# Splitting the first loads, their conversion and the first projection of a four-layer graph network by contraction chunk, with 27 warm-up transposes

## Chip, cores and metric

The kernel runs on all eight cores of one Trainium2 chip. Each core works on 8 of the 64 graphs and nothing is exchanged between cores. The metric is the device time of the slowest core, in microseconds, as the median over several executions. The kernel before takes 225.68 us (three executions, 225.4 to 226.28).

## What is computed

The input is `x` (64 graphs, 128 nodes, 256 features) and an integer adjacency `adj`. Four layers follow each other:

```
L0: q,k,v = x Wq^T+bq, x Wk^T+bk, x Wv^T+bv      8 heads of 32
    P = softmax(where(adj==0, -16384, q k^T));  z = v;  4 times: z = 0.9 P z + 0.1 v
    x = layer_norm(x + z)
L1: one head, softmax((x Wq)(x Wk)^T/16, masked) (x Wv) Wo + bo, residual, layer norm
L2: 8 heads, softmax attention with biases, Wo, residual, layer norm
L3: per label 1..4 a mean over neighbours with that label, one dense layer, a GRU cell, layer norm
```

The change touches only the very first matrix product: `k = x Wk^T` of layer 0 for the first two graphs.

## The kernel before, in words

A core handles its 8 graphs as four pairs; `@1`, `@2`, `@3` behind a step's name are the second to fourth pair, a name without a suffix is the first pair. Nothing loops in the usual sense: each engine follows a hand-written list of steps (`ORDER`, lines 56 to 134), and every step waits on counting semaphores until the steps it depends on are finished. An engine never reorders its list. A step that waits holds up all that stands behind it in the same list.

Projections are computed as three float32r products. Each operand is split into a high part (a copy rounded to float32r, ScalarE) and a low part (the difference, VectorE); a product is hi*hi + lo*hi + hi*lo. So `xT` gives `xT_hi` (ScalarE, line 585) and `xT_lo` (VectorE, line 775) in the step `x0`, and each weight matrix gives `w_hi` (ScalarE, line 577) and `w_lo` (VectorE, line 751) in the step `split`. `xT` is stored as 128 partitions x 2 contraction chunks x 256 (two graphs of 128 nodes); a weight as 128 partitions x 2 chunks x 256 outputs. A projection (`project`, line 318) takes 12 matmuls of 128x256.

At the start these things happen:

- ScalarE's queue issues the loads of the first three weight matrices, wk, wq, wv of layer 0 (line 570, 256 KB each).
- SyncE's queue issues in the order `xt col bv adj xt@1 adj@1 xt@2 xt@3 ...` (line 131); `xt` is 256 KB per pair.
- TensorE runs 32 warm-up transposes of the identity (line 391), then `k0 q0 v0 k0@1` (12 matmuls each), then the first scores `s0 s0.1` (line 361). `k0` waits for the low part of the weights and of `xT`; `q0` for its weights; `v0` for its weights and for ScalarE's `k0`, because it reuses the memory bank that ScalarE empties there.
- ScalarE's list is `x0 split split.1 split.2 k0 x0@1 x0@2 x0@3 q0 k0@1 ...` (line 77): the three weight splits, then the emptying of the k0 bank, then the x parts of the other three pairs, and only then the emptying of the q0 bank, for which the first scores wait.
- VectorE's list is `x0 split cols split.1 split.2 x0@1 x0@2 v0 ...` (line 101).

Of the kernel before, what the change touches and what calls it, by code (L numbers as in the profile page):

```python
# [8 lines left out]
P = 128  # L9
# [16 lines left out]
WARM_UP = 32  # L26
# [104 lines left out]
        "xt col bv adj xt@1 adj@1 xt@2 xt@3 adj@2 adj@3 l1 x x@1 w.3 row x@2 x@3 w.4 w.5 adjt w.6 adjt@1 adjt@2",  # L131
# [36 lines left out]
def gnn_program(nc, x, xt, adj, adjt, weights, l1_weights, cols, rows, out):  # L168
    ctx = ExitStack()
    with ctx:  # L170
# [3 lines left out]
        def sem(name):  # L174
            return ctx.enter_context(nc.semaphore(name))
# [79 lines left out]
        l1_loaded = sem("l1_loaded")  # L255
        col_loaded, bv_loaded, row_loaded, row_once_loaded, stored = (
# [27 lines left out]
        def _(sp):  # L284
            def load_xt(it):
                sp.dma_start(pairs[it].xT[:], xt[it]).then_inc(pairs[it].xt_loaded, 16)

            for step, part, it in periods("sync"):
                if step == "xt":
                    load_xt(it)  # L290
# [26 lines left out]
        def _(pe):  # L317
# [70 lines left out]

            pe.wait_ge(eye, 1)
            for _ in range(WARM_UP):  # L390
                nc.tensor.transpose(pairs[SPARE].A[:, 0:P], ident[:], ident[:])
            for step, part, it in periods("tensor"):
                p, mine = pairs[it], done["tensor"][it]

                if step == "k0":
                    weights_ready("k0")
                    pe.wait_ge(*finished(it, "vector", "x0"))
                    if it == SPARE:
                        pe.wait_ge(*finished(0, "vector", "l1w"))
                    project(p.A, [("k0", p.xT_hi, p.xT_lo)]).then_inc(mine, 1)  # L400
                if step == "q0":
                    weights_ready("q0")
                    pe.wait_ge(*finished(it, "vector", "x0"))
                    if it == SPARE:
                        pe.wait_ge(*finished(0, "vector", "l1w"))
                    project(p.B, [("q0", p.xT_hi, p.xT_lo)]).then_inc(mine, 1)
# [160 lines left out]
        def _(act):  # L567
            for j in range(3):
                i = SLOT[GROUPS[j][0]]
                act.dma_start(w_in[:, i:i + 1], weights[:, i:i + 1]).then_inc(w_loaded[j], 16)  # L570
            waited = set()
            for step, part, it in periods("scalar"):
                p, mine = pairs[it], done["scalar"][it]

                if step == "split":
                    act.wait_ge(w_loaded[GROUP[LOADED[part]]], 16)
                    nc.scalar.activation(slot(w_hi, LOADED[part]), slot(w_in, LOADED[part]), ACT.Copy).then_inc(mine, 1)  # L577
# [5 lines left out]
                if step == "x0":  # L583
                    act.wait_ge(p.xt_loaded, 16)
                    nc.scalar.activation(flat(p.xT_hi), flat(p.xT), ACT.Copy).then_inc(mine, 1)
# [151 lines left out]
        def _(dve):  # L737
# [7 lines left out]
            for step, part, it in periods("vector"):  # L745
# [27 lines left out]
                if step == "x0":  # L773
                    dve.wait_ge(*finished(it, "scalar", "x0"))
                    nc.vector.tensor_tensor(flat(p.xT_lo), flat(p.xT), flat(p.xT_hi).bitcast(F32),
                                            ALU.subtract).then_inc(mine, 1)
# [222 lines left out]
```

## Time and profile before

The profiled execution took 225.72 us. The slowest core spans 223.9 us from its first to its last instruction; 1.8 us lie outside the span.

| engine | busy us | share of span |
|---|---|---|
| TensorE (PE) | 208.0 | 93% |
| VectorE (DVE) | 183.7 | 82% |
| ScalarE (ACT) | 162.7 | 73% |
| GpSimd (POOL) | 75.9 | 34% |

The first-graph phase of all eight cores in the same execution (us from each core's start):

| core | first ACT op on xT | first k0 matmul | first score matmul | span |
|---|---|---|---|---|
| 0 | 4.36 | 7.82 | 14.52 | 223.4 |
| 1 | 5.70 | 7.86 | 14.79 | 223.2 |
| 2 | 4.85 | 7.34 | 13.58 | 221.6 |
| 3 | 6.18 | 8.19 | 15.14 | 223.9 |
| 4 | 6.27 | 8.28 | 14.96 | 223.5 |
| 5 | 4.80 | 6.81 | 14.46 | 223.3 |
| 6 | 6.36 | 8.38 | 14.80 | 222.8 |
| 7 | 4.63 | 7.64 | 13.52 | 221.5 |

A row of an engine is its busy time inside the span; the table by core shows when the same step begins on each core. The eight cores run the same program on different graphs.

### The profile page before, as it was taken

The page shows a single profiled execution, that of the slowest core. Times are in us where ns is not written, and L with a number is a line of the kernel's source. Part 1 is how long each engine was busy: PE and PEld are TensorE (multiplying, and loading weights), DVE is VectorE, ACT ScalarE, POOL GpSimd, SP SyncE. Part 2 cuts the span into 40 slices and gives each one's busy share as a digit, 9 for nine tenths or more (in the row PEclk, how much of TensorE's full clock was granted, in tenths as well). Part 3 has the DMA queues.
Part 4 walks back from the last instruction along what each step waited for, and adds up shares of the span by engine and source line. Part 5 has one row for each costly group of instructions (what it writes and reads, how often), then busy time and mean ns, then how long its engine had stood idle before and what let it go on. Part 6 is the DMA issues. An engine that isn't in the chain of part 4 may idle for free.

```text
span 223.9 us, 5697 instructions; the slowest of 8 cores (221.5 to 223.9 us)
## 1 busy us (share of the span) xinstructions
PE 208.0 (93%) x2192; PEld 189.1 (84%) x2192; DVE 183.7 (82%) x453; ACT 162.7 (73%) x536; POOL 75.9 (34%) x82
## 2 busy tenths in 40 slices
PE   7789999999899999999999899999999999999940
PEld 7779899888788899999887698888989999999930
DVE  0448987798999998989999998998879746895695
ACT  2567899999997495889899997878783465514520
POOL 1114353055803632747398255050510100011003
PEclk9999999999999999999999999999999999999985
DMA  5999994000000000000000000000000000000022
GB/s 122 270 261 353 317 308 161 3 3 4 0 3 3 0 3 4 1 0 3 1 0 3 3 0 1 4 0 0 3 0 3 0 0 3 1 3 23 0 70 94
DMA packets 5354, 11.38 MB, mean 51 GB/s; under 512 B 720, under 2 KB 2896, under 8 KB 4944
## 3 DMA queue, kind: packets, MB, share of 16 engines
q1 hardware_dynamic: 4896, 10.24, 14.5%
q10 hardware_dynamic: 432, 0.79, 1.6%
q8 instruction: 17, 0.28, 0.5%
q14 instruction: 9, 0.07, 0.1%
HBM read 9.98 MB, written 1.05 MB: 49 GB/s over the span
## 4 chain that ended last, share of the span: by engine, by line
PE 65%; DVE 18%; ACT 7%; DMA 4%; issue 2%; SPq 2%; POOL 1%; DVEq 0%
PE bank_A L327 11%; PE bank_B L327 9%; PE bank_B L521 5%; PE bank_A L521 5%; PE bank_A L338 5%; PE bank_A L361 5%; DMA xT<-in_xt 4%; DVE w_lo L751 4%; PE bank_A L375 3%; ACT E L598 3%; PE bank_B L368 3%; PE bank_A L368 3%; PE bank_B L338 3%; PE bank_A L350 2%; PE bank_B L375 2%
## 5 line engine op out<-in xcount | busy, mean ns | idle before, releaser
L714 POOL TENSOR_TENSOR E<-E,rsum 128x512 f32<-128x512 f32 x32 | 33.6, 1067 | 38.8 <-DVE rsum L792 38.7
L598 ACT ACTIVATE E<-bank_A,nmax 128x128 f32<-128x128 f32 x64 | 23.8, 448 | 2.9 <-DVE nmax L788 2.9
L598 ACT ACTIVATE E<-bank_B,nmax 128x128 f32<-128x128 f32 x64 | 24.1, 465 | 0.4 <-DVE nmax L788 0.4
L722 POOL TENSOR_TENSOR rstd<-var,minus_half 128x2 f32<-128x2 f32 x12 | 9.4, 783 | 38.2 <-DVE var L826 38.1
L361 PE MATMUL bank_A<-kT,qT 32*128 32x128 f32 x128 | 18.5, 283 | 1.0 <-ACT qT L592 0.6
L725 POOL TENSOR_TENSOR rstd<-var,minus_half 128x1 f32<-128x1 f32 x8 | 4.7, 601 | 41.4 <-DVE var L944 41.4
L361 PEld LDWEIGHTS bank_A<-kT,qT 32*128 32x128 f32 x128 | 15.5, 186 | 3.8 <-ACT E L598 0.8
L361 PE MATMUL bank_B<-kT,qT 32*128 32x128 f32 x128 | 18.5, 284 | 0.0
L598 ACT ACTIVATION_READ_ACCUMULATOR E<-bank_B,nmax 128x1 f32 x64 | 18.4, 306 | 0.0
L327 PE MATMUL bank_A<-xT_hi,w_hi 128*128 128x256 f32 x64 | 17.2, 291 | 1.2 <-DVE w_lo L751 1.2
L598 ACT ACTIVATION_READ_ACCUMULATOR E<-bank_A,nmax 128x1 f32 x64 | 17.2, 288 | 0.0
L327 PE MATMUL bank_B<-xT_hi,w_hi 128*128 128x256 f32 x64 | 17.2, 291 | 0.0
L327 PE MATMUL bank_A<-xT_hi,w_lo 128*128 128x256 f32 x64 | 16.5, 280 | 0.0
L327 PE MATMUL bank_B<-xT_hi,w_lo 128*128 128x256 f32 x64 | 16.5, 280 | 0.0
L785 DVE COPY_PREDICATED_SCALAR bank_A<-absent,fill 128x512 f32 x16 | 12.0, 748 | 5.0 <-PE bank_B L361 4.8
L751 DVE TENSOR_TENSOR w_lo<-w_in,w_hi 128x512 fp32r<-128x512 f32 x17 | 14.7, 883 | 1.6 <-ACT w_hi L577 1.6
L361 PEld LDWEIGHTS bank_B<-kT,qT 32*128 32x128 f32 x128 | 15.5, 186 | 0.0
L617 ACT ACTIVATE xT_hi<-bank_A,col 128x256 fp32r<-128x256 f32 x24 | 12.7, 601 | 2.1 <-PE bank_A L350 2.0
L327 PEld LDWEIGHTS bank_A<-xT_hi,w_hi 128*128 128x128 f32 x64 | 12.0, 188 | 1.7 <-DVE w_lo L751 1.5
L731 POOL TENSOR_TENSOR xn<-y,row 128x512 f32<-128x512 f32 x8 | 11.9, 1490 | 3.4 <-DVE y L830 3.4
L327 PEld LDWEIGHTS bank_B<-xT_hi,w_hi 128*128 128x128 f32 x64 | 12.0, 188 | 0.9 <-DVE xT_lo L836 0.3
L617 ACT ACTIVATE xT<-bank_A,col 128x256 f32<-128x256 f32 x24 | 12.7, 610 | 0.0
(203 smaller groups left out, 770.1 us busy)
## 6 DMA issues: line engine op xcount, KB each, us to landing
w_in<-in_weights SPq DMA_DIRECT2D x3, 1024.0 KB, 18.8
xT<-in_xt SPq DMA_DIRECT2D x4, 256.0 KB, 8.8
l_in<-in_l_weights SPq DMA_DIRECT2D x2, 512.0 KB, 10.7
xn<-in_x SPq DMA_DIRECT2D x4, 256.0 KB, 14.3
out<-xn SPq DMA_DIRECT2D x8, 128.0 KB, 1.8
row<-in_rows SPq DMA_DIRECT2D x1, 896.0 KB, 17.3
w_in<-in_weights ACTq DMA_DIRECT2D x3, 256.0 KB, 6.8
absent<-in_adj SPq DMA_DIRECT2D x4, 128.0 KB, 8.7
```

What stands on the lines that cost most here:

```text
L327: mm = nc.tensor.matmul(bank[:, oc * GN:(oc + 1) * GN], a, b, start=first and i == 0 and (last or oc == 0), stop=last and i == len(terms) ...
L338: mm = nc.tensor.matmul(bank, a, b, start=i == 0, stop=i == len(terms) - 1)
L361: mm = nc.tensor.matmul(bank[:, at:at + P], p.qT[hs, c, ns], p.kT[hs, c, ns], start=True, stop=True)
L368: mm = nc.tensor.transpose(bank[:, at:at + P], E[:, h, g, c], ident[:])
L375: mm = nc.tensor.matmul(bank[hh * HD:(hh + 1) * HD, c * P:(c + 1) * P], v[:, g, h * HD:(h + 1) * HD], PT[:, hh, g, c], start=True, stop=True)
L521: mm = nc.tensor.matmul(p.BA[part % 2][:, :], a[:, kc, g * P:(g + 1) * P], w[:, n:n + 2, kc, :], start=kc == 0 and j == 0, stop=kc == NC - ...
L598: a = nc.scalar.activation(p.E[:, part].rearrange("p g c n -> p (g c) n")[:, k], p.AB[part % 2][:, k * P:(k + 1) * P], ACT.Exp, bias=p.nma ...
L617: a = nc.scalar.activation(to[:, c, :], p.A[:, c * GN:(c + 1) * GN], ACT.Identity, bias=colc(f"beta{L - 1}", c), scale=colc(f"gamma{L - 1} ...
L714: nc.gpsimd.tensor_tensor(e, e, p.rsum[:, part].unsqueeze(2).to_broadcast([P, SB, P]), ALU.mult).then_inc(mine, 1)
L731: nc.gpsimd.tensor_tensor(p.xn[:], p.y[:], rowc(f"gamma{part}"), ALU.mult).then_inc(mine, 1)
L751: nc.vector.tensor_tensor(slot(w_lo, n), slot(w_in, n), slot(w_hi, n).bitcast(F32), ALU.subtract).then_inc(mine, 1)
L785: nc.vector.copy_predicated(s, m, f).then_inc(mine, 1)
```

## The change

Three things are edited. The first pair's `xT` and the first weight matrix (wk) are each loaded as two transfers of 128 KB, one per contraction chunk, with a semaphore each. Their high and low parts are made in halves, in the order x chunk 0, weight chunk 0, x chunk 1, weight chunk 1, on ScalarE and on VectorE. The first projection takes the six matmuls of chunk 0 as soon as that chunk's parts exist, then the six of chunk 1; both output halves share one accumulation group in the bank. The warm-up has 27 transposes in place of 32. The steps behind keep their order in every list.

```diff
-WARM_UP = 32
+WARM_UP = 27
 "scalar":
-  "x0 split split.1 split.2 k0 x0@1 x0@2 x0@3 q0 k0@1 ...
+  "x0 first x0.1 first.1 split.1 split.2 k0 x0@1 x0@2 x0@3 q0 k0@1 ...
 "vector":
-  "x0 split cols split.1 split.2 x0@1 x0@2 v0 ...
+  "x0 first x0.1 first.1 cols split.1 split.2 x0@1 x0@2 v0 ...
 "sync":
-  "xt col bv adj xt@1 adj@1 xt@2 xt@3 ...
+  "xt xt.1 col bv adj xt@1 adj@1 xt@2 xt@3 ...
+                if step == "xt" and it == 0:
+                    sp.dma_start(pairs[0].xT[:, part], xt[0][:, part]).then_inc(first_x[part], 16)
+            def first_projection():
+                p, n = pairs[0], NC * NC * 3
+                for kc in range(NC):
+                    pe.wait_ge(*finished(0, "vector", "x0", kc))
+                    pe.wait_ge(*finished(0, "vector", "first", kc))
+                    for oc in range(NC):
+                        w = slice(oc * P, (oc + 1) * P)
+                        for j, (a, b) in enumerate(((w_hi, p.xT_hi), (w_lo, p.xT_hi), (w_hi, p.xT_lo))):
+                            i = (kc * NC + oc) * 3 + j
+                            mm = nc.tensor.matmul(p.A[:, oc * GN:(oc + 1) * GN], a[:, 0, kc, w], b[:, kc, :],
+                                                  start=i == 0, stop=i == n - 1)
+                mm.then_inc(done["tensor"][0], 1)
-            for j in range(3):
-                i = SLOT[GROUPS[j][0]]
-                act.dma_start(w_in[:, i:i + 1], weights[:, i:i + 1]).then_inc(w_loaded[j], 16)
+            for c in range(NC):
+                act.dma_start(w_in[:, 0, c], weights[:, 0, c]).then_inc(first_w[c], 16)
+            for j in range(1, 3):
+                act.dma_start(w_in[:, j:j + 1], weights[:, j:j + 1]).then_inc(w_loaded[j], 16)
+                if step == "first":
+                    act.wait_ge(first_w[part], 16)
+                    nc.scalar.activation(w_hi[:, 0, part], w_in[:, 0, part], ACT.Copy).then_inc(mine, 1)
+                if step == "x0" and it == 0:
+                    act.wait_ge(first_x[part], 16)
+                    nc.scalar.activation(p.xT_hi[:, part], p.xT[:, part], ACT.Copy).then_inc(mine, 1)
+                if step == "first":
+                    dve.wait_ge(*finished(0, "scalar", "first", part))
+                    nc.vector.tensor_tensor(w_lo[:, 0, part], w_in[:, 0, part], w_hi[:, 0, part].bitcast(F32),
+                                            ALU.subtract).then_inc(mine, 1)
+                if step == "x0" and it == 0:
+                    dve.wait_ge(*finished(0, "scalar", "x0", part))
+                    nc.vector.tensor_tensor(p.xT_lo[:, part], p.xT[:, part], p.xT_hi[:, part].bitcast(F32),
+                                            ALU.subtract).then_inc(mine, 1)
```

## Rows read from the trace of the kernel before

**Rows 1.** View by core: span and mean granted TensorE clock.

```profile
core 0: 223.4 us, clock 0.990
core 3: 223.9 us, clock 0.984
core 4: 223.5 us, clock 0.984
core 7: 221.5 us, clock 0.986
```

**Rows 2.** Chain of waits, core 3: start us, length us, what.

```profile
4.51 9.15 DMA xT<-in_xt
13.68 0.63 ACT xT_hi L585
14.32 0.73 ACT qT L592 x2
15.14 0.34 PE bank_A L361
```

**Rows 3.** Timeline, core 3: start, length, engine, line, operation, count, [idle before <-releaser].

```profile
1.51 5.43 PE L391 MATMUL bank_A<-ident 128*128 128x128 f32 x32 [1.51 <-POOL ident L702]
6.18 0.63 ACT L585 ACTIVATE xT_hi<-xT 128x512 fp32r<-128x512 f32 x1 [2.77 <-DMA xT<-in_xt]
7.94 0.63 ACT L577 ACTIVATE w_hi<-w_in 128x512 fp32r<-128x512 f32 x1 [0.59 <-DMA w_in<-in_weights]
8.19 0.39 PE L327 MATMUL bank_A<-xT_hi,w_hi 128*128 128x256 f32 x1 [1.25 <-DVE w_lo L751]
8.61 0.69 DVE L751 TENSOR_TENSOR w_lo<-w_in,w_hi 128x512 fp32r<-128x512 f32 x1 [0.18 <-ACT w_hi L577]
10.04 0.63 ACT L577 ACTIVATE w_hi<-w_in 128x512 fp32r<-128x512 f32 x1 [1.47 <-DMA w_in<-in_weights]
10.58 0.82 ACT L592 ACTIVATE kT<-bank_A,col 128x256 f32<-128x256 f32 x2
11.54 0.36 PE L338 MATMUL bank_A<-w_hi,xT_hi 128*128 128x256 f32 x1 [0.25 <-DVE w_lo L751]
```

**Rows 4.** Timeline, first score matmul of cores 0, 4 and 7.

```profile
14.52 0.37 PE L361 MATMUL bank_A<-kT,qT 32*128 32x128 f32 x1
14.96 0.37 PE L361 MATMUL bank_A<-kT,qT 32*128 32x128 f32 x1
13.52 0.34 PE L361 MATMUL bank_A<-kT,qT 32*128 32x128 f32 x1
```

**Rows 5.** Chain of waits: core 0, core 4, then core 7 (three rows).

```profile
1.64 8.38 DMA w_in<-in_weights
...
1.17 7.95 DMA w_in<-in_weights
...
1.52 6.37 PE bank_A L391 x32
7.89 1.41 PE bank_A L327 x12
9.30 1.42 PE bank_B L327 x12
```

**Rows 6.** DMA view, core 3: queue 10 in 0:10 us, queue 1 in 205:223.9 us (packets, MB, share of 16 engines).

```profile
q10 hardware_dynamic: 432, 0.79, 36.7%
...
q1 hardware_dynamic: 1008, 0.92, 14.2%
```

**Rows 7.** Timeline, core 3, issue of the loads on both queues.

```profile
0.72 1.37 ACTq L570 DMA_DIRECT2D w_in<-in_weights  x3
1.16 0.42 SPq L298 DMA_DIRECT2D col<-in_cols  x1
1.62 0.42 SPq L300 DMA_DIRECT2D row<-in_rows  x1
```

**Rows 8.** Groups by form: 128x256 operations on ScalarE and VectorE (busy us, mean ns).

```profile
L635 ACT ACTIVATE PT_hi<-bank_B 128x256 fp32r<-128x256 f32 x4 | 1.6, 396 | 1.4 <-PE bank_B L471 1.4
L802 DVE SCALAR_TENSOR_TENSOR znat<-vnat,bank_B 128x256 f32<-128x256 f32 x12 | 4.8, 407 | 0.0
```

**Rows 9.** Stretches, core 3, core 3, core 6: length, busy by engine, PEclk, DMA share, GB/s.

```profile
5.50:6.50 1.00, 1.00 (x12) 1.00 (x11) 0.00 (x0) 0.32 (x1) 0.00 (x0) 1.00 0.62 153
218.00:220.00 2.00, 0.63 (x2) 0.23 (x2) 1.97 (x8) 0.00 (x0) 1.16 (x2) 0.50 0.00 0
...
6.50:7.50 1.00, 1.00 (x7) 1.00 (x6) 0.47 (x1) 1.00 (x2) 0.00 (x0) 1.00 1.03 255
```

More of the change, by code:

```diff
@@ L130 @@
     "sync": [
-        "xt col bv adj xt@1 adj@1 xt@2 xt@3 adj@2 adj@3 l1 x x@1 w.3 row x@2 x@3 w.4 w.5 adjt w.6 adjt@1 adjt@2",
+        "xt xt.1 col bv adj xt@1 adj@1 xt@2 xt@3 adj@2 adj@3 l1 x x@1 w.3 row x@2 x@3 w.4 w.5 adjt w.6 adjt@1 adjt@2",
         "adjt@3 store store.1 store@1 store.1@1 store@2 store.1@2 store@3 store.1@3",
@@ L255, in gnn_program @@
         l1_loaded = sem("l1_loaded")
+        first_x, first_w = ([sem(f"first_{n}_{c}") for c in range(NC)] for n in "xw")
         col_loaded, bv_loaded, row_loaded, row_once_loaded, stored = (
@@ L284, in _ @@
         def _(sp):
-            def load_xt(it):
-                sp.dma_start(pairs[it].xT[:], xt[it]).then_inc(pairs[it].xt_loaded, 16)
             for step, part, it in periods("sync"):
-                if step == "xt":
-                    load_xt(it)
+                if step == "xt" and it == 0:
+                    sp.dma_start(pairs[0].xT[:, part], xt[0][:, part]).then_inc(first_x[part], 16)
+                if step == "xt" and it > 0:
+                    sp.dma_start(pairs[it].xT[:], xt[it]).then_inc(pairs[it].xt_loaded, 16)
                 if step == "w":
@@ L393, in _ @@
                 p, mine = pairs[it], done["tensor"][it]
-                if step == "k0":
-                    weights_ready("k0")
+                if step == "k0" and it == 0:
+                    first_projection()
+                if step == "k0" and it > 0:
                     pe.wait_ge(*finished(it, "vector", "x0"))
@@ L402, in _ @@
                     weights_ready("q0")
-                    pe.wait_ge(*finished(it, "vector", "x0"))
+                    if it > 0:
+                        pe.wait_ge(*finished(it, "vector", "x0"))
                     if it == SPARE:
@@ L582, in _ @@
                     a.then_inc(mine, 1)
-                if step == "x0":
+                if step == "x0" and it > 0:
                     act.wait_ge(p.xt_loaded, 16)
@@ L772, in _ @@
                     a.then_inc(mine, 1)
-                if step == "x0":
+                if step == "first":
[6 more added lines that the diff above has]
+                                            ALU.subtract).then_inc(mine, 1)
+                if step == "x0" and it > 0:
                     dve.wait_ge(*finished(it, "scalar", "x0"))
```

62 rows, old and new, of the table ORDER are left out of this document.

## The prediction, written before the changed kernel was run

> **What bounds the kernel now.** I read the spans by core first, then the chain of waits of each core up to its first score matmul, then the timeline of that stretch. The spans run from 221.5 to 223.9 us [rows 1]. The first score matmul starts at 14.52, 14.96 and 13.52 us on cores 0, 4 and 7 [rows 4] and at 15.14 on core 3, the slowest [rows 2]. Span less that start is 208.9, 208.5, 208.0 and 208.8 us; over all eight cores it stays between 208.0 and 208.9. So what follows the first scores takes nearly the same everywhere, and the metric is the latest first-score start of eight, plus about 208.8. A change to the first projection counts as far as it moves that start on the latest cores.
>
> What sets the start differs by core. On core 3 the chain is: the load of the fourth pair's xT, issued 4.51, landed 13.66; ScalarE's x part of it, 0.63; ScalarE's emptying of the q0 bank, which stands behind it in the list, 0.73; first scores at 15.14, that is landing + 1.48 [rows 2]. Cores 5 and 6 have the same chain (starts 14.46, 14.80). On core 0 it begins with wv, issued 1.64, landed 10.02; v0 and k0@1 follow, and the scores start at landing + 4.50 [rows 4, 5]; core 1 is the same (14.79). On core 4 it begins with wq, landed 1.17 + 7.95 = 9.12 [rows 5], scores at 14.96 [rows 4]. Core 7 alone has no load in its chain: 32 warm-ups, then k0 at 7.89 and q0 at 9.30 without a pause [rows 5]. Core 2 is bound by the third pair's xT (start 13.58).
>
> **The change part by part.**
>
> *Halves of k0.* On core 3 xT landed at 6.16 and the first k0 matmul came at 8.19 [rows 3]: four whole operations in a row. Now only chunk 1 is left after the last landing. A half on ScalarE costs between 0.63/2 = 0.32 [rows 3] and 0.40 [rows 8]; on VectorE between 0.69/2 = 0.35 [rows 3] and 0.41 [rows 8]. Two halves on ScalarE and one on VectorE behind them: 0.99 to 1.21, I take 1.1. So the six matmuls of chunk 1 start at 6.16 + 1.1 = 7.3 and take half of the 1.42 us of a projection [rows 5]: k0 ends at 8.0, where it ended at 8.19 + 1.42 = 9.6. k0 ends 1.6 us earlier.
>
> *What is late next.* q0 needs wq: ScalarE starts on it at 7.94, released by the load, VectorE's part runs 8.61 to 9.30 [rows 3]. q0 starts at 9.3 instead of 9.6: 1.6 us have become 0.3. v0 needs wv, on which ScalarE starts at 10.04, again released by the load; behind it in ScalarE's list stands the emptying of the k0 bank, 10.58 to 11.40, which v0 needs as well, and v0 starts at 11.54 [rows 3]. Neither moves. From v0 on nothing is gained: 0.3 has become 0. The scores on core 3 wait for the fourth xT besides.
>
> *The other cores.* With landings kept, cores 0 and 1 are held by wv, core 4 by wq (q0 was waiting for it, k0 was long done), cores 3, 5 and 6 by the fourth xT, core 2 by the third xT. On core 7 TensorE gains, but there the fourth xT was converted from 12.06 on and its scores can start at 12.06 + 1.46 = 13.52 at best, which is where they start now. So eight of eight starts stay, and the gain of the halves is 0.0.
>
> *Five fewer warm-ups.* 27 for 32 take 5/32 of the core 7 figure of 6.37 us [rows 5], 1.0 us, off TensorE's start at its slower pace, about 0.6 us where the pace has doubled. They lie before k0, where TensorE is not late: 0.0. What stands under them is the clock; see the rivals.
>
> *Extra issues.* One more load on each queue, 0.46 us each on both queues (1.37/3 on ScalarE's [rows 7]; 1.62 - 1.16 on SyncE's [rows 7]). wq, wv, col and every xT behind are issued 0.46 later; so are ScalarE's table load and all loads behind on SyncE. Since the loads are in flight 8 to 9 us [rows 2, 5], the queue is full long before, and the landing follows the bytes ahead rather than the issue. Bounds 0 to +0.46.
>
> *Smaller packets.* 256 packets of 2 KB become 512 of 1 KB, with 32 more packets for two more completions: 288/16 = 18 more per DMA engine. Queue 10 carried 384 packets of 2 KB in 36.7% of 10 us on 16 engines, 153 ns each; the stores, 896 packets of 1 KB, took 14.2% of 18.9 us on 16 engines, 48 ns each [rows 6] (the small completion packets counted in). If a packet cost the same whatever its size, +18 x 0.048 = +0.86 us. If 1 KB really costs 48 against 153 for 2 KB, the 16 packets per engine that are cut save 16 x (153 - 96) = 0.91 us. The truth for loads that share the chip with eight cores lies between; the rates in the loading phase (153 to 255 GB/s [rows 9]) look bound by bytes and neighbours, so I take 0.
>
> The Trainium skill ("DMA: Bandwidth & Descriptors", Bandwidth) speaks against splitting: each DMA (measured there on GpSimd's path) carries about 2 us of fixed cost, mostly the completion, and small transfers use the engines badly. If that cost were serial in a queue, two more loads would add 2 us to each landing and the estimate would be near 227.8. The rows hold against it as a serial cost: issues 0.46 us apart are in flight together for 8 us.
>
> *Sum.* Halves 0.0, warm-up 0.0, issue and packets together -0.91 to +1.32; I take +0.1, a quarter of the issue cost. The profiled execution took 225.72 us (its span of 223.9 and 1.8 around it), 0.04 above the median of 225.68. Forecast 225.8 us. A measurement of this kernel can't tell less than about 0.5% (1.1 us) from no change: its three executions differ by 0.9.
>
> **The rivals.**
>
> *The gain passes through (0.10).* If the starts followed k0's end on all late cores, the 1.6 us would come off: 224.1 us. For it speaks only that later landings differ from run to run. Against it stand the load releases of q0 and v0 [rows 3]. Half of it, where wv lands earlier too, gives 224.9.
>
> *Cheaper packets (0.10).* Loads land up to 0.91 earlier: 224.8 us. For it the two packet prices [rows 6]; against, the stores ran alone.
>
> *Later loads, slower (0.12).* wv and the fourth xT land 0.46 + 0.86 = 1.3 us later, each passes in full to the start: 227.0 us. It decides from the first 0.1 us on, since six cores have a load as last releaser.
>
> *The clock, slower (0.08).* The instruction rate on TensorE doubles during the start: on core 3 it is 12 in 5.5:6.5, but on core 6 still 7 in 6.5:7.5 [rows 9] (the granted clock reads 1.00 in both). 27 transposes end at about 1.5 + 27 x 0.2 = 6.9 on such a core, before the doubling. If TensorE then idles between the half projections, the doubling may come late, and each of the 48 matmuls before the scores costs 0.24 instead of 0.12 us: up to 5.7 us more. From 6.9 to the score start of 15.1 TensorE has 8.2 us for 48 x 0.12 = 5.7 us of work, so it decides once more than about 20 of the 48 are slow, or any of the 24 behind v0's start at 11.54. If all four projections are slow, scores start at 6.9 + 11.4 = 18.3 instead of 15.1 and the time is 228.9; if v0 and k0@1 alone are, at 11.54 + 5.7 = 17.2, and the time is 227.8. That idleness lowers the clock is seen at the end: granted clock 0.50 (1.2 of 2.4 GHz) in 218:220, where TensorE is busy 0.63 of 2 us [rows 9]. Against it: on core 3 TensorE sat idle 1.25 us before k0 and its rate stayed high [rows 3], and a core whose rate is still low has its xT at about 6.4 already, so chunk 0 fills the gap. The Trainium skill ("TensorE: Matmul & The Clock Gate", Part 1) says that the slow state is the default and that sustained activity releases it. The doubling in [rows 9] agrees with that.
>
> *The halves don't come apart (inside the forecast).* If chunk 0 lands hardly before chunk 1, k0 gains 0.9 rather than 1.6 us; the time is 225.8 all the same.
>
> **How the numbers follow.** Forecast 0.60, with its own range of 225.2 to 226.5. Faster by over 0.5% is below 224.6: the gain that passes through, 0.10, and part of the cheaper packets with an unlucky median, 0.05; together 0.15. Slower by over 0.5% is above 226.8: half of the later loads, 0.06, most of the clock, 0.06, and 0.01 of the rest; together 0.13. The rest, 0.72, is within. The range 224.6 to 227.0 leaves out most of the full gain and the slow clock.
>
> **What would show it.** In the changed trace k0 should end by about 8.0 to 8.5 us on cores like 3 with the q0 weights as next wait; v0 should still be released by wv, and the first scores by the load of the fourth xT or by v0's chain, at about 15 us on the latest core. Span less first-score start should again be 208 to 209. Wrong would be: a latest start before 14.1 (halves or packets count), landings over 1 us later, a TensorE rate of 4 or 5 per half us behind 8 us, or a first-score start that has moved while the span has not.

## The result

The changed kernel takes 226.5 us (median of 20 executions, 225.37 to 227.51 but for one at 248.5), against 225.56 us for the kernel before on the same chips (20 executions). The ratio is 1.0033, 95% interval 1.0018 to 1.0048, that is +0.74 us. All comparisons here, and the medians, spans and counts below, leave out disturbed executions such as the one at 248.5; without it the changed kernel's median is 226.40. So the change costs about a third of a per cent. That is inside "within 0.5%" and inside the range, but above the +0.1 us forecast, and it is more than the measurement's own error.

The profiled execution took 226.77 us. First the page of the changed kernel: span, busy time and count of each engine, the granted clock in 40 equal slices, the two load queues (packets, MB, share of 16 engines).

```profile
span 225.0 us, 5693 instructions; the slowest of 8 cores (222.8 to 225.0 us)
PE 209.2 (93%) x2187; PEld 190.4 (85%) x2187; DVE 183.2 (81%) x455; ACT 163.2 (73%) x538; POOL 76.2 (34%) x82
PEclk9997999999999999999999999999999999999985
q1 hardware_dynamic: 5040, 10.24, 14.5%
q10 hardware_dynamic: 576, 0.79, 1.4%
```

The megabytes are those of before. Each queue has 144 more packets, 128 for the load cut in two and 16 for one more completion; queue 10 had 432 [rows 6]. What is new is the 7 in the fourth slice of the clock, 16.9 to 22.5 us of this core. The view by core of the same execution (span, mean granted TensorE clock) has the slice's core apart from the others:

```profile
core 0: 223.0 us, clock 0.990
core 3: 222.8 us, clock 0.986
core 5: 223.7 us, clock 0.986
core 6: 225.0 us, clock 0.977
core 7: 224.1 us, clock 0.983
```

The two slowest cores stand apart. Core 6 has a clock of 0.977, where the lowest of the rows shown of before is 0.984 [rows 1]; core 7 has 0.983 where it had 0.986. Core 3, the slowest before, is now the fastest.

**The halves, on core 3.** Timeline of the changed kernel (start, length, engine, line, operation, idle before and its releaser):

```profile
5.93 0.42 ACT L597 ACTIVATE xT_hi<-xT 128x256 fp32r<-128x256 f32 x1 [0.27 <-DMA xT<-in_xt]
6.26 0.36 PE L399 MATMUL bank_A<-xT_hi,w_hi 128*128 128x256 f32 x1
7.29 0.35 PE L399 MATMUL bank_A<-xT_hi,w_hi 128*128 128x256 f32 x1
9.27 0.63 ACT L600 ACTIVATE w_hi<-w_in 128x512 fp32r<-128x512 f32 x1 [1.94 <-DMA w_in<-in_weights]
10.78 0.36 PE L338 MATMUL bank_A<-w_hi,xT_hi 128*128 128x256 f32 x1 [0.99 <-ACT kT L615]
14.78 0.34 PE L361 MATMUL bank_A<-kT,qT 32*128 32x128 f32 x1 [0.96 <-ACT qT L615]
```

Line 399 is the new first projection. The x part of chunk 1 begins at 5.93; chunk 0's matmuls begin at 6.26, chunk 1's at 7.29, and k0 ends about 8.1, where it started at 8.19 before [rows 3]. v0 waits for ScalarE's emptying of the k0 bank. That step stands behind the conversion of wv in ScalarE's list, and the conversion waits for its load until 9.27, so it is the load of wv that holds v0. The first scores wait for ScalarE's emptying of the q0 bank. Over the eight cores the first k0 matmul comes at 6.05 to 7.19 us instead of 6.81 to 8.38.

**The first scores.** They start later, not earlier: at 14.17, 15.11, 15.21, 14.78, 14.62, 15.36, 14.71 and 16.11 us on cores 0 to 7, a mean of 15.01 against 14.47 before. Span less that start is 208.0 to 208.8 us on seven cores. On core 6 it is 210.3. So there are two things to explain: a start that is half a microsecond late on the mean, and on some cores something else.

**Core 6.** Chain of waits up to the first scores (start, length, what):

```profile
4.49 8.74 DMA xT<-in_xt
13.26 0.63 ACT xT_hi L608
13.89 0.74 ACT qT L615 x2
14.71 0.34 PE bank_A L361
```

The same chain as core 3 had before [rows 2], with the scores below the mean start. Then the stretches behind it (length; busy time of PE, PEld, DVE, ACT, POOL with counts; granted clock; DMA share; GB/s):

```profile
14.00:16.00 2.00, 1.29 (x17) 1.20 (x18) 0.54 (x2) 1.34 (x4) 2.00 (x3) 1.00 0.97 229
16.00:18.00 2.00, 2.00 (x13) 2.00 (x13) 1.97 (x3) 0.00 (x0) 0.27 (x1) 0.67 0.95 329
18.00:20.00 2.00, 2.00 (x12) 2.00 (x11) 1.42 (x3) 1.93 (x9) 0.00 (x0) 0.50 1.03 358
20.00:22.00 2.00, 2.00 (x17) 1.86 (x18) 1.38 (x3) 1.81 (x11) 0.07 (x1) 0.97 1.07 305
```

From 16 to 20 us TensorE is busy all the time but gets 12 or 13 instructions through per 2 us at a granted clock of 0.67 and then 0.50, the lower of its two levels (1.2 GHz). Before that it had waited 1.24 us for the scores' operand, from 13.5 to 14.7: in 14:16 it was busy 1.29 of 2 us.

**Core 7** shows the same earlier, ahead of the scores. Stretches, same columns:

```profile
6.00:8.00 2.00, 1.71 (x15) 1.51 (x13) 0.00 (x0) 0.00 (x0) 0.00 (x0) 1.00 0.79 186
8.00:10.00 2.00, 0.00 (x0) 0.00 (x0) 0.98 (x5) 0.86 (x2) 0.00 (x0) 1.00 0.97 297
10.00:12.00 2.00, 1.85 (x14) 1.85 (x15) 1.05 (x3) 1.76 (x4) 0.86 (x1) 0.93 0.99 295
12.00:14.00 2.00, 2.00 (x12) 2.00 (x11) 0.55 (x2) 0.65 (x2) 0.00 (x0) 0.50 0.88 199
14.00:16.00 2.00, 2.00 (x14) 1.99 (x13) 1.26 (x2) 1.34 (x3) 0.94 (x1) 0.72 0.98 270
```

k0 is done before 8 us, wq is not there, and TensorE stands idle from 8 to 10. When it has work again the clock goes to 0.50. In the kernel before the same core in the same stretch was

```profile
8.00:10.00 2.00, 2.00 (x20) 2.00 (x19) 0.55 (x1) 1.21 (x3) 0.86 (x1) 1.00 0.98 310
```

because k0 and then q0 ran there. An idle stretch of this length doesn't always cost the clock, though. Core 5 of the changed kernel, TensorE alone (length, busy, granted clock, DMA share, GB/s):

```profile
8.00:10.00 2.00, 0.20 (x2) 1.00 1.00 300
12.00:14.00 2.00, 2.00 (x19) 1.00 0.93 218
```

It was idle for 1.8 of the same 2 us and kept 1.00. What decides between the two cores isn't shown by any row here. The chain of waits of the changed kernel gives the price: core 0, then core 7, each v0 (line 338) and k0@1 (line 327).

```profile
10.88 1.65 PE bank_A L338 x12
12.54 1.54 PE bank_A L327 x12
...
11.83 2.56 PE bank_A L338 x12
14.39 1.79 PE bank_A L327 x12
```

The same 24 matmuls take 3.19 us on core 0 and 4.35 us on core 7. Core 7's scores start at 16.11 us, its span less that is 208.0, and its mean clock of 0.983 is lower only by this stretch.

**The pauses together.** TensorE's stretch from the first k0 matmul to the first score matmul holds the same 48 matmuls in both kernels. Its mean over the eight cores was 14.47 - 7.79 = 6.68 us and is 15.01 - 6.60 = 8.41 us. The early end moved by 1.2 us forward, the late end by 0.5 back, and the 1.7 us between are nearly all pauses (core 7's slow matmuls are 0.15 of the mean): behind k0 on core 7, before the scores on core 6.

**A finer measure.** A median of the slowest of eight cores is a blunt instrument for half a microsecond. Every execution also gives the span and the mean granted clock of all its cores. In what follows a "low-clock core" is one whose mean clock is at most 0.982 (a line drawn by me; core 7 above, at 0.983, falls on the other side of it although it had a stretch at 0.50), and "the others" are all the rest; the mean span of the others, with its standard error, shows roughly what a kernel costs when its clock is not lost. It is not the metric: a small rise of it need not reach the slowest of the eight. For the kernel before, in 91 executions, it is 222.65 +- 0.03 us (four groups of runs between 222.56 and 222.71), with 8 low-clock cores out of 728. Of these 8, 7 are among the 248 of the group in which e1 to e4 were measured and one among the 480 of the later groups, so low-clock cores are best compared within a group. For the changed kernel it is 223.30 +- 0.06 us, with 18 out of 152, whose mean span is 224.77. At least one of the eight cores has it in 12 of 19 executions, and in 9 of them it is the slowest of the eight.

### The profile page after: what moved, and what is told of

Same layout as the page of the kernel before. It is cut to its first block, busy times and chain, and to the rows that moved or that the text cites. A ratio compares the mean times of both kernels' runs of the same rounds, so it can differ in the third digit from the quotient of the medians.

```text
span 225.0 us, 5693 instructions; the slowest of 8 cores (222.8 to 225.0 us)
## 1 busy us (share of the span) xinstructions
PE 209.2 (93%) x2187; PEld 190.4 (85%) x2187; DVE 183.2 (81%) x455; ACT 163.2 (73%) x538; POOL 76.2 (34%) x82
## 4 chain that ended last, share of the span: by engine, by line
PE 64%; DVE 18%; ACT 8%; DMA 4%; issue 2%; SPq 2%; POOL 1%; DVEq 0%
PE bank_A L327 11%; PE bank_B L327 9%; PE bank_B L537 5%; PE bank_A L537 5%; PE bank_A L338 5%; ACT E L621 4%; PE bank_A L361 4%; DMA xT<-in_xt 4%; DVE w_lo L774 4%; PE bank_A L375 3%; PE bank_B L368 3%; PE bank_A L368 3%; PE bank_B L338 3%; PE bank_A L350 2%; PE bank_B L375 2%
## 5 line engine op out<-in xcount | busy, mean ns | idle before, releaser
L327 PE MATMUL bank_A<-xT_hi,w_hi 128*128 128x256 f32 x60 | 16.1, 290 | 0.0
L774 DVE TENSOR_TENSOR w_lo<-w_in,w_hi 128x512 fp32r<-128x512 f32 x16 | 14.0, 896 | 2.1 <-ACT w_hi L600 2.1
L327 PE MATMUL bank_A<-xT_hi,w_lo 128*128 128x256 f32 x60 | 15.5, 281 | 0.0
L327 PE MATMUL bank_B<-xT_lo,w_hi 128*128 128x256 f32 x64 | 12.9, 284 | 0.0
```

What stands on the lines that cost most here:

```text
L327: mm = nc.tensor.matmul(bank[:, oc * GN:(oc + 1) * GN], a, b, start=first and i == 0 and (last or oc == 0), stop=last and i == len(terms) ...
L774: nc.vector.tensor_tensor(slot(w_lo, n), slot(w_in, n), slot(w_hi, n).bitcast(F32), ALU.subtract).then_inc(mine, 1)
```

## The experiments

Theory A: the two added loads make every later load land later, and the first scores with them. Theory B: the earlier k0 leaves TensorE idle longer between k0 and the scores, and the clock falls. Rivals: the shorter warm-up; the later issue; the halves themselves. "Others" is the mean span defined above, "low" the count of low-clock cores out of all counted. The ratio is taken against the kernel before in the same group: e1 to e4, e5 to e8, e9 to e11, and e12 are four groups. e6 has three executions, e8 and e9 five each.

| kernel | median us | ratio to before (95%) | others us | low |
|---|---|---|---|---|
| before (all groups) | 225.50 | | 222.65 | 8/728 |
| changed | 226.40 | 1.0033 (1.0018 to 1.0048) | 223.30 +- 0.06 | 18/152 |
| e1 changed, warm-up 32 | 226.74 | 1.0048 (1.0016 to 1.0081) | 223.18 +- 0.09 | 12/88 |
| e2 before, warm-up 27 | 225.45 | 0.9996 (0.9966 to 1.0025) | 222.76 +- 0.08 | 4/88 |
| e3 before, both loads cut | 226.03 | 1.0008 (0.9983 to 1.0034) | 223.33 +- 0.07 | 0/80 |
| e4 changed, gaps filled | 226.28 | 1.0023 (0.9996 to 1.0049) | 223.42 +- 0.07 | 1/80 |
| e5 changed, whole loads | 225.62 | 1.0013 (0.9998 to 1.0028) | 222.69 +- 0.08 | 4/80 |
| e6 before, cut by partitions | 227.25 | 1.0067 (1.0046 to 1.0088) | 223.60 +- 0.09 | 2/24 |
| e7 before, q0 ahead | 225.12 | 0.9996 (0.9983 to 1.0009) | 222.60 +- 0.08 | 0/88 |
| e8 changed, q0 ahead | 226.08 | 1.0032 (1.0019 to 1.0044) | 223.05 +- 0.12 | 1/40 |
| e9 before, only xT cut | 228.37 | 1.0126 (1.0108 to 1.0144) | 223.69 +- 0.22 | 11/40 |
| e10 before, only wk cut | 225.39 | 0.9997 (0.9984 to 1.0010) | 222.95 +- 0.05 | 1/96 |
| e11 before, wv on SyncE | 225.38 | 0.9994 (0.9983 to 1.0005) | 222.59 +- 0.07 | 0/96 |
| e12 before, loads issued later | 225.37 | 1.0001 (0.9977 to 1.0025) | 222.62 +- 0.05 | 2/80 |

### The warm-up: e1 and e2

```diff
 e1 (on the changed kernel)      e2 (on the kernel before)
-WARM_UP = 27                   -WARM_UP = 32
+WARM_UP = 32                   +WARM_UP = 27
```

> The changed kernel with 32 warm-up transposes again. Clock theory (TensorE now idles for 2 us or more between the first projection and the second on some core, the granted clock falls to 0.5 for about 4 us there, and that core sets the time): 5 more transposes shorten the idle stretch by 0.6 to 1.0 us, so fewer cores lose the clock; time between before and after, 225.9 to 226.3. Landing theory (the two extra loads and the smaller packets bring wq, wv and the fourth xT in later, and the clock is a bystander): unchanged against the changed kernel, 226.4.

> The kernel before with 27 warm-up transposes, nothing else. Clock theory: idle before k0 grows from 1.25 us to about 1.9 us on the cores whose xT lands late; a few cores lose the clock; 225.7 to 226.3. Landing theory: no load is touched, 225.6, unchanged.

The changed kernel with 32 transposes is as slow as with 27, and has as many low-clock cores (12 of 88, 14%, against 18 of 152, 12%), where I had expected fewer. The kernel before with 27 has 4 of 88, beside 7 of 248 with 32 in the same group, and no measurable difference in time. So the five transposes show up neither as cause nor as cure: the pauses lie behind k0, and the transposes lie before it.

### The loads: e3 and e5

e3 cuts the two loads and nothing else; the conversions stay whole and wait for both halves. e5 keeps the halves in the conversions and in k0, and loads both matrices whole again.

```diff
 e3 (on the kernel before), the same for wk on ScalarE's queue
-                if step == "xt":
+                if step == "xt" and it == 0:
+                    for c in range(NC):
+                        sp.dma_start(pairs[0].xT[:, c], xt[0][:, c]).then_inc(first_x[c], 16)
...
 e5 (on the changed kernel)
-            for c in range(NC):
-                act.dma_start(w_in[:, 0, c], weights[:, 0, c]).then_inc(first_w[c], 16)
-            for j in range(1, 3):
+            for j in range(3):
...
-                    act.wait_ge(first_w[part], 16)
+                    act.wait_ge(w_loaded[0], 16)
```

> The kernel before with the first xT and wk loaded in two transfers each, but converted and projected whole, 32 warm-ups. Landing theory: the whole loss of the change shows here, 226.3 to 226.5, with wq, wv and the fourth xT starting their conversion 0.3 to 0.5 us later on average. Clock theory: k0 ends as late as before, so no idle stretch is added: 225.6 to 225.8, and no core under a mean clock of 0.983.

> The changed kernel (halves in conversion and projection, 27 warm-ups) with the first xT and wk loaded whole, as before. If the loads' share of the loss sits in the two extra transfers, the mean span of the cores that keep their clock falls back from 223.3 to 222.7 us. The halves by themselves then show whether an earlier k0 brings anything: my theory says nothing but idle time, so the clock is lost on 3 to 10 of 100 cores and the time is 225.6 to 226.0. Rival (halving the compute costs by itself): undisturbed cores stay at 223.2 or above.

e5 is the clean contrast with the changed kernel: 222.69 against 223.30 us, a difference of 0.61 +- 0.10 on a core whose clock is not lost, and e5 is where the kernel before is (222.65 over all, 222.62 in e5's group). The two were not measured in one group, but the kernel before differs by only 0.15 between any two groups. So the halves of the conversions and of k0 bring nothing and cost nothing there, and the whole +0.6 comes with the cut loads. On the metric itself the two are less far apart: 1.0013 (0.9998 to 1.0028) against 1.0033 (1.0018 to 1.0048), and these intervals overlap. In the profiled executions the mean over the cores of the start of ScalarE's conversion of wq, wv and the fourth xT is 7.71, 9.75, 13.45 us in the changed kernel, 7.35, 9.45, 12.92 in the kernel before and 7.34, 8.84, 12.62 in e5; the first scores come at 15.01, 14.47 and 14.29. Such a mean of one execution scatters: e12, which has nothing that could make it earlier than the kernel before, shows 14.08. So these three say the direction, and the size is read from the spans.

e3 has the same 223.33, but its time is below the 226.3 expected (226.03, ratio 1.0008, interval 0.9983 to 1.0034), and it isn't as clean as it was meant to be. A second wait ahead of the first activation moved ScalarE's table load behind the arrival of xT. The changed kernel, core 3, has it at

```profile
2.62 1.28 ACT L597 ACT_TABLE_LOAD   x1 [2.62 <-issue]
```

and e3, core 0, at

```profile
5.15 1.28 ACT L598 ACT_TABLE_LOAD   x1 [5.15 <-DMA xT<-in_xt]
```

In e3, e6 and e9 up to 1.3 us of delay on xT comes on top. Where the fourth xT holds the scores, that should do no harm (its conversion starts at 13.39 on the mean in e3, on four of the cores released by the load), but this isn't tested, and I rest the size of theory A on e5 alone.

e5 also has low-clock cores, 4 of 80. Its slowest core of the profiled execution, core 4 (view by core, then TensorE's stretches alone: length, busy, granted clock, DMA share, GB/s):

```profile
core 4: 224.7 us, clock 0.982
```

```profile
8.00:10.00 2.00, 0.18 (x2) 1.00 0.98 305
10.00:12.00 2.00, 1.60 (x13) 0.96 1.14 280
12.00:14.00 2.00, 2.00 (x11) 0.50 0.94 219
```

Idle for 1.8 of 2 us, and then the lower level, as on core 7 of the changed kernel. With whole loads the pause behind k0 is still there, which is what theory B says, and the kernel before has no low-clock core among 176 in e5's group. Low-clock cores are fewer than in the changed kernel (5% against 12%, in different groups), and the pauses are shorter: from k0 to the scores it is 7.61 us, between 6.68 and 8.41. In e3, which has the late loads and the late k0 (6.94 us from one to the other), none of 80 cores is below the line, where e1 in the same group has 12 of 88. So the early k0 is the part that B needs; that the late loads add to it is likely, but 4 of 80 against 18 of 152 across groups doesn't prove it.

### The pauses filled: e4

```diff
                     first_projection()
+                    fill(10)          # 10 transposes of the identity
...
 (step v0)
+                    if it == 0:
+                        fill(6)
```

> The changed kernel with 10 dummy transposes of the identity behind the first projection and 6 ahead of v0, into a bank that is not yet used, so that TensorE works while it waits for wq and wv. Clock theory: the clock holds on all cores (mean of each at or over 0.983), no core over 224.6 us, time 225.4 to 225.8, as before or a little under. Landing theory: no change against the changed kernel, 226.4 to 226.6, or later still by the 1.9 us of dummies where q0 had been ready.

Timeline and stretches of core 7 in e4:

```profile
8.86 1.25 PE L405 MATMUL bank_A<-ident 128*128 128x128 f32 x10
11.45 0.81 PE L405 MATMUL bank_A<-ident 128*128 128x128 f32 x6
```

```profile
8.00:10.00 2.00, 2.00 (x20) 1.95 (x18) 1.07 (x5) 0.63 (x1) 0.00 (x0) 1.00 0.97 261
12.00:14.00 2.00, 2.00 (x19) 1.95 (x18) 1.18 (x2) 1.43 (x3) 0.00 (x0) 1.00 0.93 223
```

TensorE has no gap on this core, the clock stays at 1.00 and passes 19 instructions in 12:14 instead of 12. Low-clock cores go from 18 of 152 in the changed kernel, and 12 of 88 for e1 in e4's own group, to 1 of 80. The mean span of the others stays at 223.42, as theory A has it. This is the cleanest separation of the two theories: filling cures B and leaves A. The median still stands at 226.28, above the 225.4 to 225.8 that I had expected if the clock were all; the filling may itself cost 0.1 (223.42 against 223.30, inside the errors). Against e1 the median is 0.46 lower, against the changed kernel 0.12, and the intervals of all three ratios overlap. So it is shown that filled pauses keep the clock, but not how much of the time that gives back.

### What in the cut loads costs: e6, e9, e10, e12

e6 cuts by partitions instead of chunks, so that packets stay 2 KB. e9 cuts xT alone, e10 wk alone. e12 cuts nothing and holds both queues back by about the time of one issue.

```diff
 e6 (e3 with the two halves taken over partitions)
+                        sp.dma_start(pairs[0].xT[c * 64:(c + 1) * 64], xt[0][c * 64:(c + 1) * 64]).then_inc(first_x[c], 16)
...
 e12 (on the kernel before), behind the first issue on each queue
+                    if it == 0:
+                        sp.wait_ge(eye, 1)
+                if j == 0:
+                    act.wait_ge(eye, 1)
```

> The kernel before with the first xT and wk each loaded in two transfers of 64 partitions: the same two extra issues as in the split by chunk, but packets of 2 KB as before. Issue theory (everything behind is issued 0.46 us later and lands that much later): undisturbed cores mean 223.2 to 223.4 us, the fourth xT converted at 13.4 on average, as with the split by chunk. Packet theory (the 256 smaller packets cost): back at 222.7 and 12.9.

> The kernel before with only the first xT loaded in two transfers (one more issue on SyncE's queue, none on ScalarE's). If the 0.65 us of the extra loads come in through SyncE's queue, where the fourth xT stands behind the new issue, undisturbed cores mean 223.1 to 223.4 us. If they come in through ScalarE's queue (wq, wv), 222.6 to 222.8.

> The kernel before with only wk loaded in two transfers (one more issue on ScalarE's queue, SyncE's untouched). Through SyncE's queue: undisturbed cores mean 222.6 to 222.8 us, unchanged. Through ScalarE's queue: 223.1 to 223.4. If each carries its part: 222.9 to 223.1 in both.

> The kernel before, every transfer as it was, but both queues wait after their first load for the identity to be built (about 1.47 us), so that everything behind is issued some 0.35 us later, with no added transfer and no smaller packet. Issue theory (what the extra loads cost is the later issue of all that stands behind): undisturbed cores mean 223.0 to 223.3 instead of 222.7, the fourth xT converted about 0.35 us later. Rival (the added transfers themselves, their packets and completions, cost): 222.6 to 222.8.

The later issue is at most a small part of it. Issues of the changed kernel on core 3 (start, length, queue, line):

```profile
0.72 0.89 ACTq L585 DMA_DIRECT2D w_in<-in_weights  x2
0.73 0.85 SPq L288 DMA_DIRECT2D xT<-in_xt  x2
1.63 0.42 SPq L298 DMA_DIRECT2D col<-in_cols  x1
```

The one of `col` has gone from 1.16 [rows 7] to 1.63, by 0.47, as the prediction had it. e12 on the same core brings it to

```profile
1.49 0.33 SPq L300 DMA_DIRECT2D col<-in_cols  x1
```

which is two thirds of that delay. For the second xT it is half (2.56 before, 2.80 in e12, 3.04 in the changed kernel on core 3), and for ScalarE's table load behind its three issues half too (2.12, 2.37, 2.62). The others of e12 are at 222.62 against 222.56 in the kernel before of the same group: 0.06 +- 0.08 us for half to two thirds of the delay. Scaled up, that is an estimate of 0.1 +- 0.15 for the whole of it.

One cut load (e10) costs 222.95 against 222.71 in its own group, +0.24 +- 0.08, and its table load is not moved. None of it reaches the metric: the ratio is 0.9997 (0.9984 to 1.0010). Two cut loads cost 0.61. Smaller packets aren't needed for the cost, as far as e6 goes: it has packets of 2 KB and yet 223.60, but with three executions and the moved table load I call that a hint. Whether it is the completions, the way that a load of half the size spreads over the 16 engines, or the order in which the queues get them, stays open.

e9 was much worse than either theory had it: 1.0126. Its core 7 (timeline):

```profile
7.32 1.28 ACT L592 ACT_TABLE_LOAD   x1 [7.32 <-DMA xT<-in_xt]
8.61 0.63 ACT L592 ACTIVATE xT_hi<-xT 128x512 fp32r<-128x512 f32 x1
10.62 0.58 PE L331 MATMUL bank_A<-xT_hi,w_hi 128*128 128x256 f32 x1 [2.96 <-DVE w_lo L758]
```

xT is there at 7.3 us, where core 7 of the kernel before converted it at 4.63; the moved table load adds 1.28, and k0 comes at 10.62 after 2.96 us of idle TensorE. Core 7 is one of the late ones: over the eight cores the wait for xT ends at 4.91 to 7.58 us in e9, a mean of 6.24, and the conversion of xT started at 4.36 to 6.36, a mean of 5.39, in the kernel before. What the two queues of core 7 had moved in 0:4 us (packets, MB, share of 16 engines), first e9, then the kernel before:

```profile
q10 hardware_dynamic: 108, 0.20, 23.4%
q1 hardware_dynamic: 156, 0.15, 21.7%
```

```profile
q10 hardware_dynamic: 162, 0.31, 26.7%
q1 hardware_dynamic: 247, 0.27, 22.1%
```

In e9 queue 10 carries whole wk in packets of 2 KB and queue 1 the cut xT in packets of 1 KB, and queue 1 gets less of the chip. In these 4 us its bytes are between 0.68 and 0.75 of queue 10's on all eight cores, where in the kernel before they are between 0.87 and 1.33. That is a hint at why e9 is worse than the changed kernel, where both queues have the small packets and core 7 had moved 0.27 MB on each; no run here tests it apart from the table load.

e9 then loses its clock on 11 of 40 cores: a third place for it. On core 7 TensorE is idle in all of 8:10, and the granted clock is 0.50 from 10 to 16 us, so here the loss comes ahead of k0, again behind an idle TensorE.

### Another order: e7, e8 and e11

e7 and e8 put the emptying of the q0 bank ahead of the fourth xT's conversion in ScalarE's list, so that the first scores don't wait for that load. e11 does so too, and moves wv to SyncE's queue behind the first xT.

```diff
 e7 (before), e8 (changed)
-k0 x0@1 x0@2 x0@3 q0 k0@1
+k0 x0@1 x0@2 q0 x0@3 k0@1
 e11
-"xt col bv adj xt@1 adj@1 xt@2 xt@3 ...
+"xt w.2 col bv xt@1 adj adj@1 xt@2 xt@3 ...
```

> The kernel before with ScalarE's emptying of the q0 bank placed ahead of the conversion of the fourth xT. If the landing of the fourth xT holds the first scores through that place in the list, cores whose chain began with it start their scores up to 1 us earlier: undisturbed cores mean 222.3 to 222.5 instead of 222.7, time 225.0 to 225.4. Rival (something else is as late, k0@1 on TensorE): 225.6, unchanged.

> The changed kernel with the same move of the q0 step. If the later fourth xT is how the extra loads reach the time, the move takes most of the 0.6 us back: undisturbed cores mean 222.6 to 222.9 instead of 223.3, with the same share of cores losing their clock (about 10 of 100), time 225.8 to 226.1. Rival (wq and wv later are the path): 223.2 and 226.4, unchanged.

> The kernel before with wv loaded by SyncE's queue right behind the first xT instead of third on ScalarE's queue, adj behind the second xT, and the emptying of the q0 bank ahead of the fourth xT on ScalarE. If v0's wait for wv is the next holder of the first scores, wv is converted before 9 us on all cores and the scores start at 13.0 to 13.8 us: undisturbed cores mean 221.6 to 222.1 and the time 224.0 to 224.8. Rival (total bytes decide, the order only moves who is late: q0 then waits for wq or k0@1 for the second xT): 222.6 and 225.5.

In e7 the time stays: 0.9996, others 222.60 against 222.62 in the same group of runs. Its profiled execution has the first scores at a mean of 14.08 (14.47 before), which is e12's number too and so within the scatter; whether e7 starts them earlier, or starts them earlier for nothing, is not settled. In e8 the others gain 0.25 +- 0.13 on the changed kernel, less than the expected 0.4 to 0.7, and the ratio stays 1.0032. It has 1 low-clock core in 40, but with five executions, and in a group where the kernel before has none in 176, that doesn't show that the move keeps the clock. e11 has the earliest wv of all (about 8.5 on the mean), but its first scores start at 14.16 on the mean instead of the expected 13.0 to 13.8, and its ratio is 0.9994. No version here beats the kernel before by more than its interval.

## Why the prediction was right or wrong

**What bounds it.** Right with one limit. The latest first-score start plus 208 to 209 held on seven of eight cores of the changed kernel, but not on core 6 (210.3), where the clock fell behind that start. The sum takes the clock of what follows for granted.

**Halves of k0: right in the main.** Chunk 1 at 7.29 for 7.3, k0's end at 8.1 for 8.0. 0.0 on the path: e5, which has the halves with whole loads, is at 222.69 against 222.65. v0 on core 3 was held by wv through ScalarE's emptying of k0, and the prediction had named both. What it had otherwise is the wait behind k0 on core 3, the q0 weights until 9.3: ScalarE had wq at 6.70 there instead of 7.94, and q0 followed k0 without a pause at 8.11. That pause came on other cores.

**Five fewer warm-ups: right**, 0.0 (e2 0.9996, e1 no better than the changed kernel).

**Issue and packets together: the step that failed.** The prediction bounded this between -0.91 and +1.32 us, counted the issues as the likely part and took a quarter of 0.46, +0.1. Measured is +0.61 per core, about +0.54 on the slowest of the others (224.23 against 223.69), inside the bounds and near the middle of their upper half. The mis-sized part is what it had put at 0, the loads themselves: half to two thirds of the issue delay cost 0.06 +- 0.08 alone (e12), so about 0.5 of the 0.6 belongs to the transfers. "The landing follows the bytes ahead rather than the issue" held for the issue; but the bytes ahead were the same and the landing moved. The price of the packet counts (+0.86 if each costs the same whatever its size) was nearer in size, but e6, with packets of 2 KB and the same cost, speaks against the size of the packets as the reason. The time fell inside the range because the range was wide, not because this step was right.

The Trainium skill ("DMA: Bandwidth & Descriptors", Anatomy of one DMA — SWDGE (gpsimd) path) puts the fixed cost of one DMA at about 2 us. Taken as a serial cost, as the prediction tried it, that gives landings 2 us later; here the fourth xT was converted 0.5 us later on the mean, so the sign agrees and the size is a quarter.

**The clock: the rival had the mechanism in part, and its chance was taken too low.** It was given 0.08, as a doubling of the rate that comes late because of gaps between the half projections. What happened is simpler: the pauses lie between k0 and the scores, where q0, v0 and the scores wait for their loads, and a clock that was up falls again (0.50 in all of 12:14 and 0.72 in 14:16 on core 7). The prediction had the idle time in its own steps (k0 ends at 8.0, q0 starts at 9.3) and excused it with core 3's 1.25 us ahead of k0. One of its signs of being wrong was a lower rate of TensorE behind 8 us, and that sign came: 12 instructions in 12:14 on core 7. Per core it is rare, 12% of core-executions against 1%. But the metric is the slowest of eight, and it occurs somewhere in 12 of 19 executions. The price was set too high: 3.2 or 2.1 us there, 1.5 measured (224.77 against 223.30), as the clock was back before the 24 matmuls were over: on core 7 v0 took 2.56 us against 1.65 on core 0, k0@1 1.79 against 1.54. It lifts the median by roughly 0.74 - 0.54 = 0.2 us. That split is loose: the seven executions of the changed kernel without a low-clock core have a median of 225.72, only 0.2 above before, and e4 without clock losses still has +0.5 (1.0023). That both parts exist is shown (e5 for the loads, e4 for the clock); how the 0.74 divides is known only to some 0.3.

**The other rivals.** The gain doesn't pass through: no core's scores start earlier for k0's sake. Packets didn't get cheaper: that side of the packet bounds is out. "Later loads, slower" was the mechanism at less than half its size: the fourth xT is converted 0.5 us later on the mean (12.92 to 13.45), and 0.54 reaches the first scores, for the 1.3 us it had. Its place was right, its weight of 0.12 against the forecast's 0.60 was not: its own list has a load as last releaser on seven cores (it wrote six), and a cost of 0.5 on them was more likely than a cost of 0.1.

## What to carry to other kernels

Making the first consumer ready earlier is worth nothing where the next operand's load is what the chain waits for: read who releases the second and the fourth step before cutting the first one. In a start where both queues are full, one more load is not free even if its issue is hidden; here each cost about a quarter to a third of a microsecond in the mean span, though one alone (e10) didn't reach the slowest core. And a gap that TensorE gets in exchange can cost its clock: with eight cores in the metric, a loss that comes once in eight core-executions is in most of the executions.

## What the runs showed that I had not expected

- A granted clock of 0.50 (1.2 of 2.4 GHz) can follow a pause of 2.4 us (core 7: none of 8:10 busy, 0.50 in 12:14, 0.72 in 14:16) or a shorter one (core 6: 1.24 us ahead of the first scores, then 0.67 in 16:18 and 0.50 in 18:20). But core 5, idle for 1.8 us of 8:10, kept 1.00. Transposes without use in the pauses keep the clock up (e4). The Trainium skill ("TensorE: Matmul & The Clock Gate", Part 1) has the lower level as the default, released by activity. The rows of cores 6 and 7 agree: the clock is back after TensorE has worked on, at 0.97 in 20:22 and 1.00 in 16:18.
- A second wait in front of ScalarE's first operation moved the 1.28 us table load from 2.1 to 2.6 us to behind the awaited load (5.15 us in e3, 7.32 us in e9).
- Cutting the packets of one queue in half and not those of the other (e9) brought the cut load 0.8 us later on the mean and 2.7 us later on core 7, and the whole kernel to 1.0126. By which mechanism isn't shown.
- The mean start of the first scores over eight cores differs by 0.4 us between two executions of kernels that take the same time (14.47 in the kernel before, 14.08 in e12), so one profile can't price a change of this size.
